# The second layer's tail in six matmuls a quarter, with the two row halves added afterwards

## The chip, the cores and the metric

The kernel runs on all 8 cores of one Trainium2 chip, each core on one image, with no exchange between them. The metric is the device time in microseconds of the slowest core. In the profile PE is TensorE (matmuls), PEld its weight loads, DVE is VectorE, ACT is ScalarE, POOL is GpSimd and SP is SyncE.

## The reference

Layer 0 of a "metaformer": channel layer norm, attention over the 1024 positions of a 32 x 32 image with 512 channels and 8 heads, a residual, then per token a small network on a few decoded features, whose rounded results are added to the token. Cut to what matters here, the network:

```
def _pipeline(h, W, b):                 # widths 160 -> 160 -> 160 -> 160, only outputs 100 and 101 are used
    for i in range(3):
        h = jnp.einsum('bspd,od->bspo', h, W[i]) + b[i]
        if i < 2:
            h = jax.nn.relu(h)
    return h

y_add = _pipeline(x_ge, Wa, ba)
y_sub = _pipeline(x_ge, Ws, bs)
y = where(m_add, y_add, where(m_sub, y_sub, x_ge))
```

Its results are rounded, so the kernel keeps them close to full precision.

## The kernel before, in words

**Stages.** A front (layer norm, values, first keys and queries), then 64 attention steps, then a back part, from about 285 us on, that projects the last rows, decodes the features and runs the network. The network works on 2048 columns (1024 tokens, two positions each), in four quarters of 512. The features of the first half of the tokens feed quarters 0 and 1, those of the second half quarters 2 and 3.

**Precision.** A product is taken from parts: a value is split into a high part (written in the format that TensorE multiplies fast, fp32r) and a low part, the rest. Weights times activations is then three matmuls: high x high, low x high, high x low. The two networks (add and sub) stand side by side: a layer's 160 outputs are 128 (the body) and 32 (the tail), and the two tails share one set of rows: 2 x 32 and 2 for a constant, in 64 columns or 66 rows.

**Letters of the back part.** Each engine walks a list, written out by hand in `BACK`, of steps (a letter and a number). No step is started before the one ahead of it in its own engine's list, and semaphores order the engines among each other. The same letter and number name one piece of work on all engines:

- F: transposes of the features F to FT; F2 and F3 (L809) need the second half's features. ScalarE copies them to FT (L1001).
- E: the first layer (L665), three pieces per quarter (E0 to E2 are quarter 0), into the banks ph. ScalarE writes the high part H1H (L1008), VectorE the low part H1L (L1319).
- I on TensorE, i on the others: the second layer's tail (L678 to L680), nine matmuls of 128x512 or 66x512 into the lower 64 rows of the bank pa[1]. i on ScalarE writes H2T's rows 0 to 63 (high part of the relu, L1013), i on VectorE its rows 64 to 127 (the low part, L1324).
- J: the second layer's body (L690 to L692), nine matmuls into pa[0]. ScalarE writes H2H (L1018), VectorE H2L (L1329). J of quarter q waits for H2L of quarter q-1.
- L: the third layer (L702 to L705), three matmuls into py from H2T, H2H, H2L; ScalarE copies the rows to YF (L1021). L3 is done token by token (L714).
- U7: transposes of the last row tile to token statistics (L799), VectorE's statistics (L1300), ScalarE's copy (L998). S1: their aggregate (L1119), K1: the root of the variance (ScalarE L911 and L913, VectorE L1091 to L1097).
- c1, C1: selection and decoding of the second half's features on VectorE (L1127 to L1181), ending with F (L1177). F frees also POOL's S1, the scaling of four tiles (L504).
- Y: transposes of YF (L827) and VectorE's results (L1188 to L1206). R: transposes of the output (L846), ScalarE's copy (L1026), then the store.

So on TensorE the order is ... E4 I0 U7 E5 J0 I1 J1 F2 F3 L0 E6 E7 L1 E8 R0 E9 E10 I2 E11 R1 J2 Y0 I3 J3 R2 L2 R3 R4 R5 Y1 L3 R6 R7. On VectorE, before: ... E3 E4 i0 U7 S1 E5 K1 J0 c1 C1 i1 J1 E6 E7 E8 E9 E10 i2 E11 J2 Y0 i3 J3 Y1 R7. On ScalarE, before: ... E3 E4 i0 E5 U7 K1 J0 c1 i1 J1 F2 F3 L0 E6 E7 L1 E8 R0 E9 E10 E11 i2 J2 R1 i3 R2 J3 L2 R3 ...

The tail of quarter q may be written over in pa[1] when VectorE has read quarter q-1's (`b_tail2lo`). `W1T` holds the tail's weights, high and low part as neighbours in memory.

Of the kernel before, what the change touches and what calls it, by code (L numbers as in the profile page):

```python
# [13 lines left out]
P = 128  # L14
# [39 lines left out]

    "b_bias", "b_ohi", "b_olo", "b_olo_pool", "a_otop", "a_half", "b_y", "b_res", "b_tok", "b_copy", "b_stat", "b_aggr", "b_var", "b_root",
    "b_vec", "b_sel", "b_scale",
    "b_zero", "b_feat", "b_ft", "b_ftc", "b_l0", "b_h1hi", "b_h1lo", "b_l1tail", "b_l1", "b_tail2hi", "b_tail2lo",
    "b_h2hi", "b_h2lo", "b_l2", "b_yf", "b_yt", "b_add", "b_back", "b_out", "b_out_right", "b_store",
)

# [6 lines left out]
def build(nc, x, x_tokens, consts, wqk, wv, wo, bo_rep, ffn, out):  # L67
    ctx = ExitStack()
    with ctx:
# [66 lines left out]
        for n, name, shape, dt in (  # L136

                *((2 * KB * n, f"XT{n}", [P, C], F32) for n in range(ST)),
                (16 * KB, "raw_wv", [P, CT, C], F32), (24 * KB, "raw_q1", [P, CT, P], F32),
                (32 * KB, "WV", [P, 2, CT, C], F32R), (48 * KB, "ffn_raw", [P, FFN_COLS], F32),  # L140
                (54 * KB, "w0h", [NF, 3 * P], F32R), (56 * KB, "w0l", [NF, 3 * P], F32),

                (0, "PH0", [P, ST, 512], F32R), (16 * KB, "PL0", [P, ST, 512], F32R),
                (32 * KB, "PH1", [P, ST, 512], F32R), (48 * KB, "PL1", [P, ST, 512], F32R),
                (64 * KB, "PR0", [P, HW], F32), (68 * KB, "PR1", [P, HW], F32),
                (72 * KB, "OB0", [D, 512], F32), (74 * KB, "OB1", [D, 512], F32),
                (76 * KB, "HL", [P, 2, 512], F32R), (80 * KB, "QK", [P, 512], F32),
                (82 * KB, "raw_q0", [P, CT, P], F32),

                (76 * KB, "OHL2", [P, 2, CT, P], F32R), (80 * KB, "OHL3", [P, 2, CT, P], F32R),  # L150

                (64 * KB, "OTOP", [D, 512], F32),

                (0, "H1H0", [P, 3, 512], F32R), (6 * KB, "H1H1", [P, 3, 512], F32R),
                (12 * KB, "H1L0", [P, 3, 512], F32R), (18 * KB, "H1L1", [P, 3, 512], F32R),
                *((at * KB, f"{name}{k}", [P, 512], F32R) for k in range(2)
                  for at, name in zip((24, 26, 28) if k == 0 else (52, 54, 56), ("H2H", "H2L", "H2T"))),
                (32 * KB, "FT", [NF, 2 * HW], F32R), (40 * KB, "YF", [8, 2 * HW], F32)):
            M[name] = nc.alloc_sbuf_tensor_at(name, shape, dt, offset=base + n)
# [86 lines left out]
BACK = {  # L246
    "tensor": """X0 F0 F1 U6 E0 E1 E2 O14 O15 E3 E4 I0 U7 E5 J0 I1 J1 F2 F3 L0 E6 E7 L1 E8 R0 E9 E10 I2
        E11 R1 J2 Y0 I3 J3 R2 L2 R3 R4 R5 Y1 L3 R6 R7""",
    "scalar": """c0 H7 X15 F0 F1 H8 U6 E0 E1 E2 E3 E4 i0 E5 U7 K1 J0 c1 i1 J1 F2 F3 L0 E6 E7 L1 E8
        R0 E9 E10 E11 i2 J2 R1 i3 R2 J3 L2 R3 R4 R5 R6 R7""",  # L250
    "vector": """c0 C0 O6 X15 H8 U6 E0 E1 E2 O7 E3 E4 i0 U7 S1 E5 K1 J0 c1 C1 i1 J1 E6 E7 E8 E9 E10 i2
        E11 J2 Y0 i3 J3 Y1 R7""",
    "gpsimd": """S0 S1""",
}

# [287 lines left out]
def tensor_program(pe, order, S, M, B):  # L543
# [126 lines left out]
    def second_layer_tail(q):  # L670
        if q == 0:
            pe.wait_ge(S["a_o"], 2 * HEADS)
        else:
            pe.wait_ge(S["b_tail2lo"], q)
        for k, K in enumerate(rows):
            pe.wait_ge(S["b_h1lo"], 3 * q + k + 1)
            high, low = W1T[0:K, k, 0, :], W1T[0:K, k, 1, :]
            pe.matmul(pa[1][0:D, :], high, H1H[q % 2][0:K, k, :], start=(k == 0), stop=False)  # L678
            pe.matmul(pa[1][0:D, :], low, H1H[q % 2][0:K, k, :], start=False, stop=False)
            mm = pe.matmul(pa[1][0:D, :], high, H1L[q % 2][0:K, k, :], start=False, stop=(k == 2))  # L680
        mm.then_inc(S["b_l1tail"], 1)

    def second_layer(q):
# [168 lines left out]
def scalar_program(act, order, S, M, B):  # L852
# [74 lines left out]
    for kind, n in order:  # L927
# [55 lines left out]
        elif kind == "H":  # L983

            if n < 2:
                act.wait_ge(S["a_proj"], PROJECTED - NCH * (1 - n))
            elif n == 2:
                act.wait_ge(S["a_qk"], 16 * QK_DMAS * PROJECTED)
            elif n != 5:
                act.wait_ge(S["b_y"], {3: 1, 4: 2, 6: 3, 7: 6, 8: 6}[n])  # L990
            t, half = O_ORDER[min(n, 7)]
            act.wait_ge(S["a_o"], 4 * t + 3 + half if t < CT - 1 else (14, 15, 16)[max(n - 6, 0)])
            here, there = pair_rows(OHL, OT, n)
            act.activation(here[0], there, ACT.Copy).then_inc(S["b_ohi"], 1)
        elif kind == "U":
            t, half = O_ORDER[n]
            act.wait_ge(S["b_tok" if n < 6 else "b_stat"], n + 1)
            act.activation(half_image(M, t, half), row_bank(B, n)[:, :], ACT.Copy).then_inc(S["b_copy"], 1)  # L998
        elif kind == "F":
            act.wait_ge(S["b_ft"], n + 1)  # L1000
            act.activation(M["FT"][:, n * 512:(n + 1) * 512], feature_bank(B, n)[0:NF, :], ACT.Copy).then_inc(S["b_ftc"], 1)  # L1001
        elif kind == "E":
            q, m = divmod(n, 3)
            act.wait_ge(S["b_l0"], n + 1)
            if q >= 2:
                act.wait_ge(S["b_l1tail"], q - 1)
                act.wait_ge(S["b_l1"], q - 1)
            act.activation(M["H1H"][q % 2][:, m, :], ph[m][:, :], ACT.Relu).then_inc(S["b_h1hi"], 1)  # L1008
        elif kind == "i":
            act.wait_ge(S["b_l1tail"], n + 1)  # L1010
            if n >= 2:
                act.wait_ge(S["b_l2"], n - 1)
            act.activation(M["H2T"][n % 2][0:D, :], pa[1][0:D, :], ACT.Relu).then_inc(S["b_tail2hi"], 1)  # L1013
        elif kind == "J":
            act.wait_ge(S["b_l1"], n + 1)
            if n >= 2:
                act.wait_ge(S["b_l2"], n - 1)
            act.activation(M["H2H"][n % 2][:, :], pa[0][:, :], ACT.Relu).then_inc(S["b_h2hi"], 1)  # L1018
        elif kind == "L":
            act.wait_ge(S["b_l2"], n + 1)  # L1020
            act.activation(M["YF"][:, n * 512:(n + 1) * 512], py[0:8, :], ACT.Copy).then_inc(S["b_yf"], 1)  # L1021
        elif kind == "R":
            t, half = R_ORDER[n]
            act.wait_ge(S["b_back"], n + 1)
            cs = slice(0, 2 * P if n == 7 else 4 * P)
            act.activation(half_image(M, t, half)[:, cs], channel_bank(B, n)[:, cs], ACT.Copy)\  # L1026
               .then_inc(S["b_out"], 1)
# [9 lines left out]
def vector_program(dve, order, S, M, B):  # L1037
# [188 lines left out]
    for kind, n in order:  # L1226
# [89 lines left out]
        elif kind == "E":  # L1316
# [2 lines left out]
            dve.scalar_tensor_tensor(out=M["H1L"][q % 2][:, m, :], in0=ph[m][:, :], scalar=0.0,  # L1319
                                     in1=f32(M["H1H"][q % 2][:, m, :]), op0=ALU.max, op1=ALU.subtract)\  # L1320
               .then_inc(S["b_h1lo"], 1)
        elif kind == "i":
            dve.wait_ge(S["b_tail2hi"], n + 1)
            dve.scalar_tensor_tensor(out=M["H2T"][n % 2][D:P, :], in0=pa[1][0:D, :], scalar=0.0,  # L1324
                                     in1=f32(M["H2T"][n % 2][0:D, :]), op0=ALU.max, op1=ALU.subtract)\
               .then_inc(S["b_tail2lo"], 1)
        elif kind == "J":
# [84 lines left out]
```

## Time and profile before

| what | value |
|---|---|
| three runs, slowest core | 336.97, 338.54, 339.14 us, median 338.54 |
| the profiled execution's own time | 337.87 us |
| its span on the slowest core (core 7) | 335.9 us |
| spans of the cores | 334.0 to 335.9 us |
| granted TensorE clock, mean by core | 0.991 to 0.997 |
| busy: TensorE, VectorE, ScalarE, POOL | 321.0, 257.4, 222.6, 132.4 us |

The time of an execution is that of its span and some 2 us around it. The stretch that the change touches lies between 300 and 330 us of the span. A matmul in the timelines is shown with a modelled end (about 0.39 us) and overlaps the next; what it costs is the distance to the next start.

### The profile page before, as it was taken

How to read it: one execution, taken by the hardware profiler on the slowest of the kernel's cores; microseconds unless marked ns; L12 is line 12 of the kernel's file. 1: busy time of each engine (PE TensorE's matmuls, PEld its weight loads, DVE VectorE, ACT ScalarE, POOL GpSimd, SP SyncE). 2: the span in 40 equal slices, each digit the busy share in tenths (PEclk: the TensorE clock that was granted, in tenths of full speed). 3: DMA queues.
4: the chain of work that ended last, by engine and by line, in shares of the span. 5: the costliest groups of instructions: out<-in, count | busy, mean ns of one | idle time of the engine just before them, and what ended most of it. 6: DMA issues, size and time to landing. Idle time of an engine off the chain costs nothing.

```text
span 335.9 us, 4904 instructions; the slowest of 8 cores (334.0 to 335.9 us)
## 1 busy us (share of the span) xinstructions
PE 321.0 (96%) x1690; PEld 259.2 (77%) x1690; DVE 257.4 (77%) x508; ACT 222.6 (66%) x408; POOL 132.4 (39%) x129
## 2 busy tenths in 40 slices
PE   8699999999999999999999999989999999999994
PEld 7587878787878788888888888868788877666573
DVE  2578648978787778878878788898979798978553
ACT  1466436767676786876868868896666575455733
POOL 0213115342743552663554534484653443330300
PEclk9899999999999999999999999999999999999999
DMA  6921033003313124411410333348000000000004
GB/s 138 345 84 32 0 96 95 0 2 94 94 33 94 38 60 125 96 31 32 111 46 1 96 94 125 96 109 239 1 0 2 0 2 0 0 3 0 31 32 187
DMA packets 12312, 22.35 MB, mean 67 GB/s; under 512 B 1280, under 2 KB 3456, under 8 KB 12160
## 3 DMA queue, kind: packets, MB, share of 16 engines
q1 hardware_dynamic: 12288, 22.05, 24.4%
q8 instruction: 13, 0.21, 0.3%
q14 instruction: 11, 0.09, 0.1%
HBM read 9.46 MB, written 2.10 MB: 34 GB/s over the span
## 4 chain that ended last, share of the span: by engine, by line
PE 77%; DVE 12%; DMA 5%; ACT 4%; issue 2%; SPq 0%; POOL 0%; ACTq 0%
PE pT L585 15%; PE pJ L557 9%; PE pO L601 8%; PE pO L602 8%; PE pS L574 8%; PE pS L575 8%; PE pJ L635 6%; PE pv L773 4%; DMA X<-in_x_tokens 3%; DVE PL L1078 2%; PE pq L557 2%; DMA KHL<-KHL 2%; ACT OB L874 1%; DVE OT L1062 1%; DVE OT L1061 1%
## 5 line engine op out<-in xcount | busy, mean ns | idle before, releaser
L457 POOL TENSOR_SCALAR PR<-PR,rinv 128x1024 f32<-128x1024 f32 x64 | 72.0, 1126 | 115.7 <-DVE rinv L1052 115.7
L1078 DVE TENSOR_TENSOR PL<-pT,PH 128x512 fp32r<-128x512 f32 x128 | 82.2, 684 | 23.1 <-ACT PH L896 22.3
L896 ACT ACTIVATE PH<-pT 128x512 fp32r<-128x512 f32 x128 | 69.6, 596 | 42.3 <-PE pT L585 42.0
L1048 DVE TENSOR_REDUCE nmax<-pS 128x1 f32<-128x1024 f32 x64 | 78.0, 1219 | 12.1 <-PE pS L575 11.8
L865 ACT ACTIVATE PR<-pS,nmax 128x1024 f32<-128x1024 f32 x64 | 71.6, 1119 | 2.0 <-DVE nmax L1048 1.5
L585 PE MATMUL pT<-consts,PR 128*128 128x128 f32 x512 | 67.3, 274 | 3.5 <-DVE PL L1078 2.4
L585 PEld LDWEIGHTS pT<-consts,PR 128*128 128x128 f32 x512 | 58.7, 141 | 14.7 <-issue 4.8
L574 PE MATMUL pS<-KHL,QS 128*128 128x512 f32 x128 | 50.7, 396 | 0.1
L575 PE MATMUL pS<-KHL,QS 128*128 128x512 f32 x128 | 50.3, 393 | 0.0
L601 PE MATMUL pO<-PH,VS 128*128 128x512 f32 x120 | 48.7, 406 | 0.5 <-DVE OT L1062 0.5
L602 PE MATMUL pO<-PL,VS 128*128 128x512 f32 x120 | 47.3, 394 | 0.0
L557 PE MATMUL pJ<-XH,WQ 128*128 128x512 f32 x96 | 29.2, 414 | 0.0
L574 PEld LDWEIGHTS pS<-KHL,QS 128*128 128x128 f32 x128 | 24.0, 188 | 5.8 <-DMA KHL<-KHL 0.5
L575 PEld LDWEIGHTS pS<-KHL,QS 128*128 128x128 f32 x128 | 24.0, 188 | 5.4
L601 PEld LDWEIGHTS pO<-PH,VS 128*128 128x128 f32 x120 | 22.6, 188 | 5.2 <-issue 0.7
L602 PEld LDWEIGHTS pO<-PL,VS 128*128 128x128 f32 x120 | 22.6, 188 | 4.4
L773 PE MATMUL pv<-WV,XH 128*128 128x512 f32 x64 | 18.5, 416 | 0.0
L635 PE MATMUL pJ<-XL,OHL 128*128 128x512 f32 x64 | 17.8, 406 | 0.6 <-DVE OHL L1288 0.4
L557 PEld LDWEIGHTS pJ<-XH,WQ 128*128 128x128 f32 x96 | 16.3, 189 | 2.1
L463 POOL TENSOR_TENSOR HL<-QK,HL 128x512 fp32r<-128x512 f32 x11 | 14.2, 1288 | 4.5 <-ACT HL L906 4.5
L557 PE MATMUL pJ<-XL,WQ 128*128 128x512 f32 x48 | 14.9, 409 | 0.0
L874 ACT ACTIVATE OB<-pO,consts 64x512 f32<-64x512 f32 x15 | 10.3, 685 | 6.8 <-PE pO L602 6.6
(208 smaller groups left out, 453.1 us busy)
## 6 DMA issues: line engine op xcount, KB each, us to landing
KHL<-HL SPq DMA_DIRECT2D x22, 256.0 KB, 3.5
QS<-HL SPq DMA_DIRECT2D x22, 128.0 KB, 3.1
X<-in_x_tokens SPq DMA_DIRECT2D x4, 512.0 KB, 10.1
raw_q<-in_wqk SPq DMA_DIRECT2D x8, 256.0 KB, 3.7
raw_wv<-in_wv SPq DMA_DIRECT2D x2, 512.0 KB, 9.9
KHL<-KHL SPq DMA_DIRECT2D x2, 512.0 KB, 4.8
raw_image<-in_wo SPq DMA_DIRECT2D x1, 1024.0 KB, 7.4
X<-in_x SPq DMA_DIRECT2D x2, 512.0 KB, 7.2
```

Source lines behind the costliest of these rows:

```text
L457: pool.tensor_scalar(PR[g % 2][:, :], PR[g % 2][:, :], M["rinv"][:, g:g + 1], 1.0, ALU.mult, ALU.mult)\
L557: mm = pe.matmul(bank[:, :], W[:, w, k, :], xx[:, k, chunk * 512:(chunk + 1) * 512], start=(n == 0), stop=(n == len(passes) - 1))
L574: pe.matmul(pS[g % 2][:, cs], q, KHL[h % 2][:, 0, cs], start=True, stop=False)
L575: mm = pe.matmul(pS[g % 2][:, cs], q, KHL[h % 2][:, 1, cs], start=False, stop=True)
L585: mm = pe.transpose(pT[half][:, k * P:(k + 1) * P], PR[g % 2][:, kb * P:(kb + 1) * P], ident)
L601: pe.matmul(bank[:, :], v, PH[ck % 2][:, kb, :], start=(kb == 0), stop=False)
L602: mm = pe.matmul(bank[:, :], v, PL[ck % 2][:, kb, :], start=False, stop=(kb == ST - 1))
L635: mm = pe.matmul(pJ[:, :], OHL[t][:, z, k, :], WO[w][:, k, :], start=(m == 0), stop=(m == 11))
L865: act.activation(PR[g % 2][:, :], pS[g % 2][:, :], ACT.Exp, bias=nmax[:, g:g + 1], accum_out=rsum[:, g:g + 1]).then_inc(S["a_exp"], 1)
L896: act.activation(PH[ck % 2][:, 4 * half:4 * half + 4, (g % 4) * P:(g % 4 + 1) * P], pT[half][:, :].rearrange("p (k n) -> p k n", k=4), ACT ...
L1048: dve.tensor_reduce(nmax[:, g:g + 1], pS[g % 2][:, :], AX.X, ALU.max, negate=True).then_inc(S["a_max"], 1)
L1078: dve.tensor_tensor(PL[ck % 2][:, ks, qs], pT[half][:, :].rearrange("p (k n) -> p k n", k=4), f32(PH[ck % 2][:, ks, qs]), ALU.subtract).th ...
```

## The change

The tail's high and low weights, 64 columns each, are given to TensorE as one weight tile of 128 columns. One matmul with H1H then writes high x high to rows 0 to 63 of pa[1] and low x high to rows 64 to 127. With the high x low matmul (rows 0 to 63) that makes two for each of the three row groups: six instead of nine a quarter. The two halves are added afterwards by a new step k: ScalarE copies rows 64 to 127 to SBUF (TLOW), VectorE adds rows 0 to 63 to it, into SBUF (TSUM0 or TSUM1). Step i reads TSUM instead of pa[1]. The next quarter's tail waits for the sum (`b_tail2sum`) instead of for i. In the lists k takes i's old place, and i goes further back: on ScalarE i0 behind U7, i1 behind F3, i2 behind R1, i3 behind k3; on VectorE i0 behind K1, i1 behind J1, i2 behind E11, i3 behind k3. The three new tiles lie in memory that the attention steps have left by then.

```diff
@@ -149,7 +149,8 @@
 
                 (76 * KB, "OHL2", [P, 2, CT, P], F32R), (80 * KB, "OHL3", [P, 2, CT, P], F32R),
 
-                (64 * KB, "OTOP", [D, 512], F32),
+                (64 * KB, "OTOP", [D, 512], F32), (66 * KB, "TLOW", [D, 512], F32),
+                (68 * KB, "TSUM0", [D, 512], F32), (70 * KB, "TSUM1", [D, 512], F32),
 
                 (0, "H1H0", [P, 3, 512], F32R), (6 * KB, "H1H1", [P, 3, 512], F32R),
                 (12 * KB, "H1L0", [P, 3, 512], F32R), (18 * KB, "H1L1", [P, 3, 512], F32R),
@@ -246,10 +247,10 @@
 BACK = {
     "tensor": """X0 F0 F1 U6 E0 E1 E2 O14 O15 E3 E4 I0 U7 E5 J0 I1 J1 F2 F3 L0 E6 E7 L1 E8 R0 E9 E10 I2
         E11 R1 J2 Y0 I3 J3 R2 L2 R3 R4 R5 Y1 L3 R6 R7""",
-    "scalar": """c0 H7 X15 F0 F1 H8 U6 E0 E1 E2 E3 E4 i0 E5 U7 K1 J0 c1 i1 J1 F2 F3 L0 E6 E7 L1 E8
-        R0 E9 E10 E11 i2 J2 R1 i3 R2 J3 L2 R3 R4 R5 R6 R7""",
-    "vector": """c0 C0 O6 X15 H8 U6 E0 E1 E2 O7 E3 E4 i0 U7 S1 E5 K1 J0 c1 C1 i1 J1 E6 E7 E8 E9 E10 i2
-        E11 J2 Y0 i3 J3 Y1 R7""",
+    "scalar": """c0 H7 X15 F0 F1 H8 U6 E0 E1 E2 E3 E4 k0 E5 U7 i0 K1 J0 c1 k1 J1 F2 F3 i1 L0 E6 E7 L1 E8
+        R0 E9 E10 E11 k2 R1 i2 J2 k3 i3 R2 J3 L2 R3 R4 R5 R6 R7""",
+    "vector": """c0 C0 O6 X15 H8 U6 E0 E1 E2 O7 E3 E4 k0 U7 S1 E5 K1 i0 J0 c1 C1 k1 J1 i1 E6 E7 E8 E9 E10 k2
+        E11 i2 J2 Y0 k3 i3 J3 Y1 R7""",
     "gpsimd": """S0 S1""",
 }
 
@@ -671,13 +672,15 @@
         if q == 0:
             pe.wait_ge(S["a_o"], 2 * HEADS)
         else:
-            pe.wait_ge(S["b_tail2lo"], q)
+            pe.wait_ge(S["b_tail2sum"], q)
         for k, K in enumerate(rows):
             pe.wait_ge(S["b_h1lo"], 3 * q + k + 1)
-            high, low = W1T[0:K, k, 0, :], W1T[0:K, k, 1, :]
-            pe.matmul(pa[1][0:D, :], high, H1H[q % 2][0:K, k, :], start=(k == 0), stop=False)
-            pe.matmul(pa[1][0:D, :], low, H1H[q % 2][0:K, k, :], start=False, stop=False)
-            mm = pe.matmul(pa[1][0:D, :], high, H1L[q % 2][0:K, k, :], start=False, stop=(k == 2))
+            high, both = W1T[0:K, k, 0, :], W1T[0:K, k, :, :].rearrange("p z n -> p (z n)")
+            if k == 2:
+                pe.matmul(pa[1][0:D, :], high, H1L[q % 2][0:K, k, :], start=False, stop=False)
+            mm = pe.matmul(pa[1][:, :], both, H1H[q % 2][0:K, k, :], start=(k == 0), stop=(k == 2))
+            if k < 2:
+                pe.matmul(pa[1][0:D, :], high, H1L[q % 2][0:K, k, :], start=False, stop=False)
         mm.then_inc(S["b_l1tail"], 1)
 
     def second_layer(q):
@@ -1006,11 +1009,16 @@
                 act.wait_ge(S["b_l1tail"], q - 1)
                 act.wait_ge(S["b_l1"], q - 1)
             act.activation(M["H1H"][q % 2][:, m, :], ph[m][:, :], ACT.Relu).then_inc(S["b_h1hi"], 1)
+        elif kind == "k":
+            act.wait_ge(S["b_l1tail"], n + 1)
+            if n >= 1:
+                act.wait_ge(S["b_tail2sum"], n)
+            act.activation(M["TLOW"][:, :], pa[1][D:P, :], ACT.Copy).then_inc(S["b_tail2low"], 1)
         elif kind == "i":
-            act.wait_ge(S["b_l1tail"], n + 1)
+            act.wait_ge(S["b_tail2sum"], n + 1)
             if n >= 2:
                 act.wait_ge(S["b_l2"], n - 1)
-            act.activation(M["H2T"][n % 2][0:D, :], pa[1][0:D, :], ACT.Relu).then_inc(S["b_tail2hi"], 1)
+            act.activation(M["H2T"][n % 2][0:D, :], M[f"TSUM{n % 2}"][:, :], ACT.Relu).then_inc(S["b_tail2hi"], 1)
         elif kind == "J":
             act.wait_ge(S["b_l1"], n + 1)
             if n >= 2:
@@ -1319,9 +1327,14 @@
             dve.scalar_tensor_tensor(out=M["H1L"][q % 2][:, m, :], in0=ph[m][:, :], scalar=0.0,
                                      in1=f32(M["H1H"][q % 2][:, m, :]), op0=ALU.max, op1=ALU.subtract)\
                .then_inc(S["b_h1lo"], 1)
+        elif kind == "k":
+            dve.wait_ge(S["b_tail2low"], n + 1)
+            if n >= 2:
+                dve.wait_ge(S["b_tail2lo"], n - 1)
+            dve.tensor_tensor(M[f"TSUM{n % 2}"][:, :], pa[1][0:D, :], M["TLOW"][:, :], ALU.add).then_inc(S["b_tail2sum"], 1)
         elif kind == "i":
             dve.wait_ge(S["b_tail2hi"], n + 1)
-            dve.scalar_tensor_tensor(out=M["H2T"][n % 2][D:P, :], in0=pa[1][0:D, :], scalar=0.0,
+            dve.scalar_tensor_tensor(out=M["H2T"][n % 2][D:P, :], in0=M[f"TSUM{n % 2}"][:, :], scalar=0.0,
                                      in1=f32(M["H2T"][n % 2][0:D, :]), op0=ALU.max, op1=ALU.subtract)\
                .then_inc(S["b_tail2lo"], 1)
         elif kind == "J":
```

## Rows read from the trace of the kernel before

**Rows 1.** The page's first part: TensorE's busy us, share of the span, instructions.
```profile
PE 321.0 (96%) x1690; PEld 259.2 (77%) x1690; DVE 257.4 (77%) x508; ACT 222.6 (66%) x408; POOL 132.4 (39%) x129
```

**Rows 2.** The chain of waits from 300 us on: start us, us, what.
```profile
302.39 0.60 ACT H2T L1013
...
309.88 0.47 DVE F L1177 x2
...
330.75 1.59 issue
```

**Rows 3.** TensorE's timeline, same stretch: start us, us, instruction [idle before, releaser].
```profile
305.33 0.40 PE L678 MATMUL pa<-H1H,W1T 128*64 128x512 f32 x1
...
307.43 0.47 PE L690 MATMUL pa<-H1H,W1H 128*128 128x512 f32 x1
...
310.40 0.61 PE L809 MATMUL pl<-consts,F 128*32 128x128 f32 x4 [0.65 <-DVE F L1177]
...
312.91 0.47 PE L702 MATMUL py<-H2T,W2S 128*128 128x512 f32 x1
...
321.38 0.45 PE L678 MATMUL pa<-H1H,W1T 128*64 128x512 f32 x1
...
323.51 0.40 PE L690 MATMUL pa<-H1H,W1H 128*128 128x512 f32 x1
...
325.59 0.60 PE L846 MATMUL pr<-consts,X 128*128 128x128 f32 x4
```

**Rows 4.** Weight loads of tile pa: ns min/median/max, first and last start.
```profile
L678 PEld LDWEIGHTS pa<-H1H,W1T x12: 133/134/135, 300.0 to 322.6; 128*64 128x64 f32 x8, 66*64 66x64 f32 x4
...
L690 PEld LDWEIGHTS pa<-H1H,W1H x12: 186/188/190, 303.1 to 324.7; 128*128 128x128 f32 x8, 66*128 66x128 f32 x4
```

**Rows 5.** Instructions of line 906: ns min/median/max.
```profile
L906 ACT ACTIVATE HL<-QK x11: 632/633/636, 73.5 to 203.8; 128x512 fp32r<-128x512 f32 x11
```

**Rows 6.** ScalarE's timeline from 300 us on.
```profile
305.52 0.20 ACT L911 ACTIVATE b_r<-b_ev 128x4 f32<-128x4 f32 x1 [0.27 <-DVE b_ev L1084]
...
311.05 0.59 ACT L1001 ACTIVATE FT<-pl 32x512 fp32r<-32x512 f32 x1 [0.67 <-PE pl L809]
311.54 0.57 ACT L1001 ACTIVATE FT<-pr 32x512 fp32r<-32x512 f32 x1
```

**Rows 7.** VectorE's timeline, same stretch.
```profile
298.22 1.89 DVE L1319 SCALAR_TENSOR_TENSOR H1L<-ph,H1H 128x512 fp32r<-128x512 f32 x3 [1.16 <-ACT H1H L1008]
...
303.73 0.89 DVE L1300 BATCH_NORM_STATS2 b_stats<-pr 128x6 f32<-128x128 f32 x4
...
306.59 0.16 DVE L1097 SCALAR_TENSOR_TENSOR b_nb<-b_mv,b_r 128x4 f32<-128x4 f32 x1
306.67 0.69 DVE L1329 SCALAR_TENSOR_TENSOR H2L<-pa,H2H 128x512 fp32r<-128x512 f32 x1
...
310.43 0.68 DVE L1324 SCALAR_TENSOR_TENSOR H2T<-pa,H2T 64x512 fp32r<-64x512 f32 x1
311.15 0.69 DVE L1329 SCALAR_TENSOR_TENSOR H2L<-pa,H2H 128x512 fp32r<-128x512 f32 x1
```

**Rows 8.** POOL's timeline at 250 us and from 300 us on.
```profile
249.91 1.30 POOL L475 TENSOR_TENSOR raw_image<-raw_image,bo_all 128x512 f32<-128x512 f32 x1
...
310.54 3.02 POOL L504 TENSOR_SCALAR raw_image<-raw_image,r,b_nb 128x512 f32<-128x512 f32 x4 [11.00 <-DVE F L1177]
```

**Rows 9.** VectorE's timeline at 250 us.
```profile
250.69 1.07 DVE L1288 TENSOR_TENSOR OHL<-OT,OHL 128x512 fp32r<-128x512 f32 x1
```

**Rows 10.** Stretches: us, busy us of each engine, then granted clock, DMA share, GB/s.
```profile
10.00:15.00 5.00, 2.67 (x17) 2.37 (x17) 1.96 (x5) 3.09 (x5) 2.51 (x2) 0.85 1.05 377
...
332.30:333.20 0.90, 0.63 (x4) 0.42 (x4) 0.19 (x1) 0.38 (x1) 0.00 (x0) 1.00 0.69 264
```

**Rows 11.** TensorE's timeline from 12 us on.
```profile
12.33 1.10 PE L744 MATMUL pq<-consts,X 128*128 128x128 f32 x8 [2.89 <-DMA X<-in_x_tokens]
...
14.89 2.04 PE L773 MATMUL pv<-WV,XH 128*128 128x512 f32 x4
```

More of the change, by code:

```diff
@@ L56 @@
     "b_vec", "b_sel", "b_scale",
-    "b_zero", "b_feat", "b_ft", "b_ftc", "b_l0", "b_h1hi", "b_h1lo", "b_l1tail", "b_l1", "b_tail2hi", "b_tail2lo",
+    "b_zero", "b_feat", "b_ft", "b_ftc", "b_l0", "b_h1hi", "b_h1lo", "b_l1tail", "b_tail2low", "b_tail2sum", "b_l1", "b_tail2hi", "b_tail2lo",
     "b_h2hi", "b_h2lo", "b_l2", "b_yf", "b_yt", "b_add", "b_back", "b_out", "b_out_right", "b_store",
```

## The prediction

> **What bounds the kernel now.** I read the page first. TensorE (PE in the profile) is busy for 321.0 us, 96% of the span [rows 1], but the page cannot say what the second layer's tail is worth: that work stands only in the last 36 us. So I went on to the chain of waits from 300 us on, where the reader should look for the places at which the chain leaves TensorE. It does so once for long: from 302.39 to 310.35 us it runs through ScalarE's and VectorE's work (the tail's high and low parts, the statistics of the last row tile, the root, H2L, the features of the second half) and comes back with F [rows 2]. From there to 330.75 it is nearly all TensorE. Then the four engines' timelines of that stretch, to see who queues behind whom. Two more things stand in TensorE's timeline. J1 begins at 307.43, right when H2L of quarter 0 is written (306.67 + 0.69), and F2 begins at 310.40 after 0.65 us of idleness that F ends [rows 3, 7]. So quarters 0 and 1 run in the shade of VectorE, and quarters 2 and 3 are TensorE's own path.
>
> **What is removed.** Three matmuls a quarter. In quarter 3 the nine take from 321.38 to 323.51, 2.13 us; the nine of J3 behind them, with 128 output columns, take 2.08 to 325.59 [rows 3]. So the columns make no difference, and one matmul is 0.233 us (the first of a run some more). The wider weights load in 0.188 instead of 0.134 us [rows 4], which still lies under a matmul of 0.233. So 3 x 0.233 = 0.70 us a quarter, 2.8 us in all, if it all counted.
>
> **What is added.** Per quarter: one ScalarE copy of rows 64 to 127 (k), one VectorE add (k), and both halves of "i" now read SBUF. The ScalarE copy is taken at L1013's 0.60 [rows 2]. "i" on ScalarE goes from PSUM to SBUF as its source; the nearest row is the copy QK to HL, 0.633 [rows 5], so I take 0.63 and 0.53 to the next start (0.49 between neighbours now, 311.05 to 311.54 [rows 6]). On VectorE the add and the new "i" keep the 0.68 of L1324. To the next start L1324 needs 0.72 (310.43 to 311.15) where L1319 with 128 rows needs 0.60 (three in 1.89, the last of them about 0.69) [rows 7]; those are the ends for the add, and I take 0.72, its own 64 rows being nearest. The Trainium skill (VectorE: DVE Perf Modes, "Two Vector instructions with no wait between them") puts such a hold down to a change of the half that is written; by that the add, which stays in rows 0 to 63, is not held. It would make the sum of quarter 0 below 0.12 us better.
>
> **Quarter 0.** Tail sum I0 ends 0.70 earlier. k on ScalarE at 301.69, the add at 302.31, and behind it the statistics of U7 at 303.03 instead of 303.73: -0.70 [rows 7]. U7's copy on ScalarE follows 0.92 later at 303.95, then the new i0 at 304.44, and it is queued ahead of the root K1. K1's logarithm, at 305.52 now behind b_ev [rows 6], could start at 304.82, but starts only at 304.44 + 0.53 = 304.97, so the root is done 0.55 earlier than now, not 0.70. On VectorE b_nb goes to 306.04, and between it and H2L now stands i0 of VectorE, 0.72. H2L: 306.67 - 0.55 + 0.72 = 306.84, +0.17. The ends are +0.05 (add not held) and +0.25. Behind H2L are queued the selection c1 and the features C1 without a wait on TensorE: F2 at 310.57, +0.17. Meanwhile TensorE has gained 0.70 twice and gives it back: I1 starts at 304.63 instead of 305.33 [rows 3] and ends near 306.1, J1 waits for H2L until about 307.6, an idle stretch of 1.4 us, and F2 waits for F. Quarters 0 and 1 bring nothing; they cost 0.17.
>
> **Quarter 1.** Its k on ScalarE (about 307) is free. Its add stands behind C1, at 310.6, and is done by 311.3. i1 on ScalarE has been moved behind F2 and F3, whose copies start now at 311.05 and 311.54 [rows 6], then at 311.22 and 311.71. So i1 runs from 312.20 to 312.83, i1 of VectorE from 312.87 to 313.55, and L1 on TensorE, which waits for it, starts at 313.61 instead of 312.91 [rows 3]. That is +0.70 (0.17 inherited, 0.53 new), where i1 of VectorE is over at 311.11 now [rows 7]. This is the new wait of the change. Behind i1 on ScalarE stand L0's copy and E6, E7 (+0.5 + 0.17 each), which are needed only by E9 and by I2's later steps, about 1 us later.
>
> **Quarters 2 and 3.** I2 begins 0.70 late and is 0.70 shorter: E11, J2 and Y0 stand where they stand now. k2 takes the place of i2 on both engines (behind E11 on ScalarE); its sum, due near 320.0, is wanted by I3 only at 321.4. i2 then falls in VectorE's gap ahead of J2's low part and is wanted at L2, 326. I3 is 0.70 shorter and nothing catches J3 (H2L of quarter 2 is there at 322.2, J3 starts at 322.9), R2, L2 or L3 (the last sum and i3 are over near 326.1, L3 starts near 328.1). The outputs' transposes and the stores follow: the end moves by 0.17 + 0.53 - 0.70 - 0.70 = -0.70 us. POOL's scaling begins when F is there and ends near 313.7, far ahead of the rows that want it.
>
> **A port between VectorE and POOL.** The new i1 of VectorE reads two SBUF tensors while POOL scales its four tiles from 310.54 (then 310.71) on. What the rows show: with POOL at L475 from 249.91 to 251.21, VectorE's L1288, issued at 250.69, took 1.07 us, 0.39 more than the 0.68 of such a shape [rows 8, 9]. It so began its work at 251.08, 0.13 before POOL's end. Now i1 is ready at 312.87. POOL's third tile runs from about 312.22 to 312.98, so by the same 0.13 it lets go at 312.85, and the fourth starts at 312.97. i1 falls into that crack of 0.12 us and would cost nothing; that is my forecast, by a narrow margin. If the fourth tile is ahead of it, it waits until 313.61. The Trainium skill (SBUF — State Buffer, "SBUF: two separate sides") says that a VectorE op with two SBUF inputs and a GpSimd op that reads SBUF lock each other out for a whole instruction, whoever is first. By that rule, the trace's 1.07 agrees, and the first rival below is what it would do here.
>
> **The rivals.** (a) i1 is locked out by the fourth tile: it starts at 313.61 and ends at 314.29, L1 at 314.35, +1.44 instead of +0.70. The end is then at +0.04: no change. For it: four POOL tiles stand back to back (3.02 us for four [rows 8]), so their queue may never let go. Against: the crack is there in the timings. (b) Quarters 0 and 1 pay too, up to -2.8 us: it would need H2L or F not to be what TensorE waits for; J1 and F2 both start right behind VectorE [rows 3, 7]. A part of it, 0.5 to 1 us, is possible if i1 on ScalarE gets ahead of what I think or the holds are shorter. (c) Slower: TensorE's clock. The change opens an idle stretch of 1.4 us ahead of J1 and keeps the 0.65 ahead of F2. The granted clock was 1.00 in the stretch from 332.30 on, right behind the last wait of the kernel, for which TensorE waited 1.59 us, and 0.85 in the stretch that holds 2.89 us of idleness before 12.33; four matmuls soon after, from 14.89, took 2.04 us, about twice the 0.233 each [rows 2, 10, 11]. The new gap is shorter than either. Were the clock to fall to its lower level, 1.2 GHz, there, J1's nine matmuls would take 2.1 us more, of which the wait for F hides 0.65: the end at -0.70 + 1.45 = +0.75. With F2 to E7 (2.4 us of matmuls) also at that level and L1's 0.70 of waiting as cover it is +2.4, so 339.3 to 340.9, about 340.1. (d) That the change doesn't do what it says (the six matmuls take the time of nine) has nothing for it: same rows, same count of streamed columns. Then the tail would cost +0.17 + 0.53 + 0.7 = +1.4 us, 339.9.
>
> **How the numbers follow.** The profiled execution took 337.87 us beside a span of 335.9, so by the sum 337.17. That execution lies 0.67 below the median of the three runs (338.54), and against that median the forecast is 338.54 - 0.70 = 337.8. Chances: forecast 0.50; (a) 0.30, 338.6; (b) in part or whole 0.11, 335.7 to 337.2; (c) 0.04; (d) and others 0.05. The three runs alone spread from 336.97 to 339.14, so the range is 336.3 to 339.2: it takes in (a), the small form of (b), the bounds of +0.05 to +0.25 and that spread. About 1% (3.4 us) is what a measurement of this kernel can tell from no change. Only all of (b), with luck, comes near -1%, and only the worst of (c) near +1%: faster 0.03, within 1% 0.94, slower 0.03.
>
> **What would show it.** The six matmuls of L678's loop 1.4 us from first to last in each quarter; J1 after an idle gap of about 1.4 us that H2L ends; F2 0.05 to 0.25 later than now, counted from I0's start; L1 with an idle gap of some 0.7 us in front, ended by i1's low part on VectorE; I3 to the end 0.70 closer. i1's own duration tells (a): 0.68 or about 1.4. POOL's fourth tile longer than 0.77 would show that i1 went first. I am wrong if F2 comes early (then ScalarE's or VectorE's order has slack that I missed), if L1 waits for something else, or if the granted clock leaves 1.00 after 306.

## The result and the profile after

The changed kernel took 339.97 us (median of 20 runs, lowest 337.56) beside 338.36 us of the kernel before on the same chip (20 runs, lowest 336.59). The ratio is 1.0047, with a 95% interval of 1.0025 to 1.0069: slower by some 1.6 us, where 0.7 us less was forecast. The profiled execution took 339.87 us, with a span of 336.8. Slow executions (a die over 1% longer than the other at a lower clock, or a time over 1.5% above the kernel's fastest; two of these 20) are left out of the ratios and of the counts over executions below, and the one profiled in experiment 1 is such an execution.

The cores show what no sum over one core can. First the span and mean granted TensorE clock of each core, after:

```profile
core 0: 334.0 us, clock 0.993
core 1: 336.3 us, clock 0.987
core 2: 336.8 us, clock 0.986
core 3: 336.9 us, clock 0.986
core 4: 333.9 us, clock 0.997
core 5: 333.8 us, clock 0.993
core 6: 334.0 us, clock 0.987
core 7: 333.1 us, clock 0.994
```

Three cores are some 3 us behind the rest. Two of them, 1 and 2, lost it in the stretch of the change. Core 3 lost it at the start of the kernel: its clock was 0.87 from 10 to 15 us and 0.79 from 15 to 20, and it reached I0 at 300.57 us, the others between 297.42 and 298.53. Some cores lose time there before the change as well (core 4's clock was 0.74 from 5 to 10 us). Core 3's stretch of the change is undisturbed, so in this execution a core without a fall there is as slow as one with. The first part of the page, after, to be set beside [rows 1], hardly moves:

```profile
PE 321.3 (95%) x1678; PEld 259.3 (77%) x1678; DVE 259.5 (77%) x512; ACT 224.7 (67%) x412; POOL 132.8 (39%) x129
```

Twelve matmuls are gone, and TensorE is busy as long as before. What the change does by its order is best read on core 3. TensorE's timeline there, to be set beside [rows 3] (times differ by when a core starts; read distances):

```profile
300.57 0.50 PE L681 MATMUL pa<-H1H,W1T 128*128 128x512 f32 x1
...
308.17 0.50 PE L693 MATMUL pa<-H1H,W1H 128*128 128x512 f32 x1 [1.37 <-DVE H2L L1342]
...
311.16 0.61 PE L812 MATMUL pl<-consts,F 128*32 128x128 f32 x4 [0.64 <-DVE F L1185]
...
314.17 0.50 PE L705 MATMUL py<-H2T,W2S 128*128 128x512 f32 x1 [0.60 <-DVE H2T L1337]
...
322.03 0.50 PE L681 MATMUL pa<-H1H,W1T 128*128 128x512 f32 x1
322.37 0.39 PE L683 MATMUL pa<-H1L,W1T 128*64 128x512 f32 x1
...
323.53 0.40 PE L693 MATMUL pa<-H1H,W1H 128*128 128x512 f32 x1
...
332.36 0.66 PE L849 MATMUL pr<-consts,raw_image 128*128 128x128 f32 x2 [1.58 <-issue]
```

There are three waits in six microseconds: J1's for H2L, F2's for F, and a new one, L1's for i1's low part. VectorE's timeline of core 3, to be set beside [rows 7]:

```profile
302.93 0.68 DVE L1334 TENSOR_TENSOR TSUM<-pa,TLOW 64x512 f32<-64x512 f32 x1 [0.50 <-ACT TLOW L1016]
303.53 0.87 DVE L1308 BATCH_NORM_STATS2 b_stats<-pr 128x6 f32<-128x128 f32 x4
...
306.51 0.16 DVE L1105 SCALAR_TENSOR_TENSOR b_nb<-b_mv,b_r 128x4 f32<-128x4 f32 x1
306.71 0.69 DVE L1337 SCALAR_TENSOR_TENSOR H2T<-TSUM,H2T 64x512 fp32r<-64x512 f32 x1
...
313.43 0.69 DVE L1337 SCALAR_TENSOR_TENSOR H2T<-TSUM,H2T 64x512 fp32r<-64x512 f32 x1 [1.06 <-ACT H2T L1021]
```

ScalarE's i1 ahead of it, and POOL's four tiles, to be set beside [rows 8]:

```profile
312.79 0.61 ACT L1021 ACTIVATE H2T<-TSUM 64x512 fp32r<-64x512 f32 x1
```
```profile
311.31 3.46 POOL L505 TENSOR_SCALAR raw_image<-raw_image,r,b_nb 128x512 f32<-128x512 f32 x4 [11.24 <-DVE F L1185]
```

Measured on every core in the same way, from I0's first matmul to F2, from F2 to L1, and from L1 to the transposes behind the last wait (where one value stands for several cores, they lie within 0.04 us of it, in the sum within 0.05):

| us | I0 to F2 | F2 to L1 | L1 to the last transposes | sum |
|---|---|---|---|---|
| before, all 8 cores | 10.34 | 2.51 | 19.41 | 32.24 to 32.30 |
| after, 6 cores | 10.55 | 3.01 | 18.18 | 31.74 |
| after, cores 1 and 2 | 10.55 | 3.00 | 21.21, 21.27 | 34.77, 34.82 |

So six cores gain 0.53 us, and two lose 2.5. Stretches of core 1 and then of core 4 show what tells them apart (us, busy us of each engine with the number of instructions, then the granted clock, DMA share, GB/s):

```profile
310.00:314.00 4.00, 3.41 (x13) 1.67 (x12) 2.42 (x4) 3.66 (x9) 2.05 (x3) 1.00 0.00 0
314.00:318.00 4.00, 4.00 (x11) 2.18 (x11) 1.54 (x3) 1.47 (x4) 0.00 (x0) 0.52 0.18 68
318.00:322.00 4.00, 4.00 (x15) 3.00 (x14) 1.97 (x3) 2.12 (x5) 0.00 (x0) 0.62 0.17 66
```
```profile
310.00:314.00 4.00, 3.40 (x16) 1.73 (x14) 2.25 (x4) 3.67 (x8) 2.67 (x3) 1.00 0.00 0
314.00:318.00 4.00, 4.00 (x18) 2.56 (x18) 1.98 (x3) 2.86 (x7) 0.00 (x0) 1.00 0.18 68
```

Core 1's clock is at its lower level, 1.2 GHz, for most of the time from 314 to 321 us. Its TensorE timeline:

```profile
308.45 0.61 PE L812 MATMUL pl<-consts,F 128*32 128x128 f32 x4 [0.62 <-DVE F L1185]
...
311.45 0.50 PE L705 MATMUL py<-H2T,W2S 128*128 128x512 f32 x1 [0.59 <-DVE H2T L1337]
...
314.03 0.67 PE L681 MATMUL pa<-H1H,W1T 128*128 128x512 f32 x1
314.50 0.63 PE L683 MATMUL pa<-H1L,W1T 128*64 128x512 f32 x1
...
320.96 0.43 PE L693 MATMUL pa<-H1H,W1H 66*128 66x512 f32 x1
```

From 314.50 on the matmuls stand 0.43 us apart where they stand 0.233 apart on a core at 2.4 GHz. The clock fell some 2.7 us after L1's wait (1.00 until 314.00, then 0.52 up to 318.00), with TensorE at work without a break by then. It fell well behind J1's longer wait: J1's own nine matmuls, F2 and L1 all ran at full speed.

### The profile page after: what moved, and what is told of

Same layout as the page of the kernel before. It is cut to its first block, busy times and chain, and to the rows that moved or that the text cites. A ratio compares the mean times of both kernels' runs of the same rounds, so it can differ in the third digit from the quotient of the medians.

```text
span 336.8 us, 4893 instructions; the slowest of 8 cores (333.1 to 336.9 us)
## 1 busy us (share of the span) xinstructions
PE 321.3 (95%) x1678; PEld 259.3 (77%) x1678; DVE 259.5 (77%) x512; ACT 224.7 (67%) x412; POOL 132.8 (39%) x129
## 4 chain that ended last, share of the span: by engine, by line
PE 78%; DVE 11%; ACT 5%; DMA 3%; issue 2%; SPq 0%; POOL 0%; ACTq 0%
PE pT L586 15%; PE pJ L558 9%; PE pO L602 8%; PE pO L603 8%; PE pS L576 8%; PE pS L575 8%; PE pJ L636 6%; PE pv L776 4%; DMA X<-in_x_tokens 3%; PE pq L558 2%; DVE PL L1086 2%; ACT OB L877 1%; DVE OT L1070 1%; DVE OT L1069 1%; PE pa L681 1%
## 5 line engine op out<-in xcount | busy, mean ns | idle before, releaser
L776 PE MATMUL pv<-WV,XH 128*128 128x512 f32 x64 | 17.6, 400 | 0.3 <-ACT XH L953 0.3
```

## The experiments

The first theory was that J1's new wait of 1.37 us lets the clock fall late, the rival that the short waits ahead of F2 and L1 do. Below, "fell" means a core whose granted clock dropped somewhere from J1 to the last quarter, "clean" one whose did not. All ratios are to the kernel before, in runs on the same chip; the 95% interval stands in brackets.

**1. Filling J1's wait.** Spare matmuls into the free bank py, D, stand ahead of J1:

```diff
-    "tensor": """... I0 U7 E5 J0 I1 J1 F2 F3 L0 ...
+    "tensor": """... I0 U7 E5 J0 I1 D5 J1 F2 F3 L0 ...
...
+    def fill(bank, h1h, count):
+        for _ in range(count):
+            pe.matmul(bank[:, :], W1H[:, 0, :], h1h[:, 0, :], start=True, stop=True)
...
+            fill(py, H1H[0], n)
```

> The changed kernel with five spare matmuls of 128x512 on TensorE between I1 and J1 (into the bank py, not used until L0), where it sits idle for 1.37 us waiting for H2L. They take 5 x 0.233 = 1.17 us, so they should move nothing by themselves. Theory (clock): the changed kernel's work is 0.5 us shorter than before on a core whose clock holds; the time is lost on single cores that fall to half clock about 314 us into the span, because TensorE is thinly used between 306 and 314. Then more work here makes the kernel faster: no or fewer cores with matmuls 0.43 us apart between 312 and 322, ratio to before 0.997 to 1.000 instead of 1.0047. Rival (work): the loss lies in what ScalarE and VectorE were given; the fill changes nothing there and the ratio stays near 1.005. Rival (the small gaps ahead of F2 and L1 decide, not this one): cores still fall as often, ratio 1.003 to 1.005.

Measured: 340.81 us, 1.0059 [1.0024, 1.0095]; three of eight cores fell (0, 2 and 3). J1's wait is down to 0.20 us, and the ratio is no better than the change's. Core 3, its stretches with the columns as above, and the waits in its TensorE timeline:

```profile
310.00:314.00 4.00, 3.40 (x14) 1.78 (x13) 2.08 (x4) 3.66 (x9) 2.38 (x3) 0.99 0.00 0
314.00:318.00 4.00, 4.00 (x9) 1.84 (x8) 1.87 (x3) 1.47 (x3) 0.00 (x0) 0.50 0.18 68
318.00:322.00 4.00, 4.00 (x12) 3.13 (x12) 1.97 (x3) 2.42 (x4) 0.00 (x0) 0.50 0.17 66
322.00:326.00 4.00, 4.00 (x16) 2.52 (x16) 1.92 (x8) 0.60 (x1) 0.00 (x0) 0.50 0.00 0
```
```profile
305.79 0.50 PE L693 MATMUL pa<-H1H,W1H 128*128 128x512 f32 x1 [0.20 <-DVE H2L L1353]
308.78 0.61 PE L823 MATMUL pl<-consts,F 128*32 128x128 f32 x4 [0.64 <-DVE F L1196]
311.79 0.50 PE L705 MATMUL py<-H2T,W2S 128*128 128x512 f32 x1 [0.60 <-DVE H2T L1348]
```

Two cores (2 and 3) took 37.76 and 37.75 us for the tail, where clean ones took 31.72: a fall can last long enough to cost 6.0 us. This execution took 343.12 us. The theory that J1's wait is the cause falls here.

**2. Filling all three.** D5 ahead of J1, D2 ahead of F2, and two spare matmuls into pa[1], G2, ahead of L1.

```diff
-    "tensor": """... I1 J1 F2 F3 L0 E6 E7 L1 E8 ...
+    "tensor": """... I1 D5 J1 D2 F2 F3 L0 E6 E7 G2 L1 E8 ...
```

> As the one before, and also two spare matmuls behind J1 (ahead of F2, idle 0.64 us) and two ahead of L1 (idle 0.60 us, into pa[1] after its sum is taken). Each pair takes 0.47 us, inside its gap. Theory (clock): no core falls in the tail at all, ratio 0.996 to 0.999, the slowest core some 334.5 to 335.5 us long. If the gap ahead of J1 alone decides, this one equals the one before. Rival (work): ratio near 1.005, and if a pair runs over its gap, up to 0.2 us more.

Measured: 338.44 us, 1.0005 [0.9975, 1.0035]. No core fell; all took 31.71 to 31.75 us. The 0.53 us that the change saves on a clean core is there on all cores, though the interval is too wide to show it, and the ratio lies above what was expected. The profiled execution took 339.81 us all the same, since cores 3 and 6 lost time at the start of the kernel (I0 at 301.49 and 302.01 us). Beside experiment 1, measured on the same chip, the median is 2.4 us lower.

**3. A longer wait at J1.** VectorE does one more add ahead of H2L:

```diff
-    "vector": """... K1 i0 J0 c1 C1 k1 ...
+    "vector": """... K1 i0 g0 J0 c1 C1 k1 ...
+            dve.tensor_tensor(M["TSUM1"][:, :], M["TSUM0"][:, :], M["TSUM0"][:, :], ALU.add)
```

> The changed kernel with one more VectorE addition (64x512, into a tile not in use) between i0 and H2L of quarter 0, so that J1, F and all behind them come 0.6 to 0.72 us later and TensorE's idle time ahead of J1 grows from 1.37 to about 2.0 us. By work alone the kernel is 0.6 to 0.7 us longer than the changed one: ratio to before about 1.0067. Theory (clock): most cores fall to half clock for some us, each at a cost of about 3 us, so that nearly every run has one: ratio 1.010 to 1.015. Rival (work): 1.006 to 1.007.

Measured: 340.48 us, 1.0077 [1.0043, 1.011], less than the theory had and more than the longer wait alone. J1 waits 1.93 to 1.97 us. On five cores the clock falls right there, from 0.3 us ahead of J1's start (core 2, the first two fences) to 1.3 us behind it (core 1, the third), and on none behind L1.

```profile
306.00:310.00 4.00, 4.00 (x13) 3.12 (x14) 3.51 (x20) 0.23 (x1) 0.89 (x2) 0.61 0.00 0
```
```profile
305.98 0.80 PE L693 MATMUL pa<-H1H,W1H 128*128 128x512 f32 x1 [1.96 <-DVE H2L L1344]
```
```profile
309.91 0.50 PE L693 MATMUL pa<-H1H,W1H 128*128 128x512 f32 x1 [1.96 <-DVE H2L L1344]
...
311.53 0.63 PE L693 MATMUL pa<-H1H,W1H 66*128 66x512 f32 x1
```

Each of the five took 33.06 to 33.13 us against 32.32 on the three clean ones: only 0.75 us, since the wait for F swallows most of it. So J1's wait can drop the clock when it is longer; at 1.37 us no fall began at it on any of 24 profiled cores (after, 5, 9). What this profile shows, 0.05 us more than before on a clean core and 0.75 for a fall, is far from the 2.6 us of the ratio: where the other executions lost the rest is not shown.

**4. i0 later, i1 earlier.** In the changed kernel, i0 is no longer ahead of H2L: it stands behind c1 on ScalarE and behind C1 on VectorE. i1 of ScalarE stands between F2 and F3 instead of behind both:

```diff
-    "scalar": """... U7 i0 K1 J0 c1 k1 J1 F2 F3 i1 L0 ...
+    "scalar": """... U7 K1 J0 c1 i0 k1 J1 F2 i1 F3 L0 ...
-    "vector": """... K1 i0 J0 c1 C1 k1 ...
+    "vector": """... K1 J0 c1 C1 i0 k1 ...
```

> The changed kernel with i moved: i0 on VectorE behind C1 instead of ahead of H2L, on ScalarE behind c1 instead of ahead of the root; i1 on ScalarE between F2's and F3's copies instead of behind both. Theory: F and F2 come 0.72 + 0.12 = 0.8 us earlier than in the changed kernel; TensorE's idle time ahead of J1 shrinks to about 0.6 us; L1 waits no longer or 0.1 us. On a core whose clock holds the kernel is 0.8 + 0.4 = 1.2 us shorter than the changed one. With the gap halved, cores seldom fall: ratio to before 0.993 to 0.997. Rival (clock falls from the thin stretch, not from this gap): ratio 0.997 to 1.001 with falls still seen. Rival (L0, which needs i0's low part, becomes the wait): F2 early but L0 idle 0.1 to 0.3 us.

Measured: 342.0 us, 1.0111 [1.0059, 1.0162], the slowest of all, where a gain was expected. The clean tail is 30.9 us as expected, 0.84 shorter than the change's. But L1's wait did not close: it grew to 0.79 and now YF ends it, ScalarE's copy of L0's result, which stands behind i1 and F3 on ScalarE. So this kernel did not do what it was made for, and its expectation failed with it. Core 4 fell, from 311.3 to some 321.5 us, and took 35.49. The profiled execution (338.41 us) is the fastest of the six, so it shows less than the usual loss:

```profile
309.87 0.47 PE L705 MATMUL py<-H2T,W2S 128*128 128x512 f32 x1 [0.79 <-ACT YF L1029]
```
```profile
310.00:314.00 4.00, 4.00 (x12) 2.15 (x13) 2.39 (x4) 3.39 (x7) 0.82 (x2) 0.66 0.07 27
```

**5. Filling L1's wait alone.** The changed kernel with G2 and nothing else:

```diff
-    "tensor": """... F3 L0 E6 E7 L1 E8 ...
+    "tensor": """... F3 L0 E6 E7 G2 L1 E8 ...
```

> The changed kernel with two spare matmuls ahead of L1 alone (into pa[1], 0.47 of the 0.60 us idle there); the waits ahead of J1 (1.37) and F2 (0.64) stay. The last four runs showed cores falling with the wait ahead of J1 filled (three of eight) and none in the eight profiled cores with all three filled, so the stretch from F2 to E8 carries it. Theory (the new wait ahead of L1 is what makes that stretch thin enough): no or hardly any falls, ratio to before 0.998 to 1.001, and from I0's start to the last transposes 31.7 us on every core. Rival (the wait ahead of F2, which the kernel before has too, weighs as much): falls on one core in eight, ratio 1.003 to 1.006.

Measured: 339.19 us, 1.0022 [0.9995, 1.005], between the two expectations. The 0.53 us of a clean core alone would give 0.9984, just below the interval, so this ratio does not prove by itself that L1's wait carries the loss. The profiled execution is plainer: no core fell, all took 31.69 to 31.77 us, with J1's wait of 1.37 and F2's of 0.62 still open. Core 1, where L1 (311.10) now follows the spare matmuls at once:

```profile
305.11 0.50 PE L693 MATMUL pa<-H1H,W1H 128*128 128x512 f32 x1 [1.37 <-DVE H2L L1353]
308.09 0.61 PE L823 MATMUL pl<-consts,F 128*32 128x128 f32 x4 [0.62 <-DVE F L1196]
...
310.42 0.73 PE L732 MATMUL pa<-H1H,W1H 128*128 128x512 f32 x2
311.10 0.50 PE L705 MATMUL py<-H2T,W2S 128*128 128x512 f32 x1
```

**6. The wait without the change.** The kernel before, nine matmuls a quarter and all, only with i1 moved back as the change moves it:

```diff
-    "scalar": """... K1 J0 c1 i1 J1 F2 F3 L0 ...
-    "vector": """... c1 C1 i1 J1 E6 ...
+    "scalar": """... K1 J0 c1 J1 F2 F3 i1 L0 ...
+    "vector": """... c1 C1 J1 i1 E6 ...
```

> The kernel before (nine matmuls a quarter, no step k) with one thing of the change: i1 behind F3 on ScalarE and behind J1 on VectorE. L1 then waits for it: 0.5 us later, F2 not later, 0.1 us earlier at most 0.7 since VectorE's H2L of quarter 1 is not in front of F. From I0's start to the last transposes 32.3 + 0.5 = 32.8 us on a core whose clock holds: ratio 1.0015 from that alone. Theory (the thin stretch F2 to E8 lets cores fall): single cores at 35.8 or more, ratio 1.005 to 1.008, though not one matmul was removed. Rival (it takes the six matmuls too, or the long wait ahead of J1): no falls, ratio 1.001 to 1.002.

Measured: 339.7 us, 1.005 [1.0027, 1.0074], the change's own loss with no matmul removed. Two of eight cores fell; L1 waits 0.56 us. Core 1:

```profile
309.14 0.61 PE L809 MATMUL pl<-consts,F 128*32 128x128 f32 x4 [0.63 <-DVE F L1177]
...
312.11 0.50 PE L702 MATMUL py<-H2T,W2S 128*128 128x512 f32 x1 [0.56 <-DVE H2T L1324]
```
```profile
314.00:318.00 4.00, 4.00 (x11) 2.07 (x11) 1.98 (x3) 1.69 (x4) 0.00 (x0) 0.60 0.17 66
```

A clean core took 32.73 us here, 0.46 more than before. The ratio is worth 1.7 us, so most of it is more than a clean core pays; the two cores that fell took 34.28, 2.0 more than before, where 35.8 or more had been expected.

**7. Real work in L1's wait.** Experiment 4 with E8 and R0 ahead of L1, on TensorE and ScalarE:

```diff
-    "tensor": """... L0 E6 E7 L1 E8 R0 E9 ...
+    "tensor": """... L0 E6 E7 E8 R0 L1 E9 ...
```

> The changed kernel with i0 and i1 moved as in the run before last (30.9 us from I0 to the last transposes on a core whose clock held) and with E8 and R0 ahead of L1 on TensorE and ScalarE, so that the wait ahead of L1 (0.79 us there) lies under work that is there anyway. Work alone: 30.9 - 0.7 = 30.2 us, 2.0 us shorter than before. Theory: with L1's wait gone and J1's at 0.4 us, falls become as rare as before: ratio 0.993 to 0.996. Rival (F2's wait of 0.65 and J1's of 0.4 are enough): falls stay, ratio 0.998 to 1.004.

Measured: 336.08 us, 0.9958 [0.9931, 0.9986]: faster than the kernel before, as expected. No core fell, all took 30.56 us, where 30.2 had been expected. L1 (310.09) starts without a wait, while J1 and F2 still wait 0.40 and 0.65:

```profile
303.90 0.50 PE L693 MATMUL pa<-H1H,W1H 128*128 128x512 f32 x1 [0.40 <-DVE H2L L1342]
306.89 0.61 PE L812 MATMUL pl<-consts,F 128*32 128x128 f32 x4 [0.65 <-DVE F L1185]
...
310.09 0.47 PE L705 MATMUL py<-H2T,W2S 128*128 128x512 f32 x1
```

**8. The same with the other waits filled.** Experiment 7 with `I1 D1 J1 D2 F2` on TensorE.

> The same, with one spare matmul ahead of J1 (0.23 of 0.4 us) and two ahead of F2 (0.47 of 0.65 us). Work alone gives the same 30.2 us. Theory: no falls in the tail, ratio 0.992 to 0.995, at or under the kernel without the spare matmuls. Rival: the spare matmuls cost what they take, 0.2 to 0.7 us more, with no fewer falls.

Measured: 336.77 us, 0.9954 [0.9924, 0.9984], a little above the ratio expected; no core fell, 30.57 us. Filling the waits of J1 and F2 adds nothing once L1's is closed.

**9. The cover alone.** The changed kernel with i0 and i1 where the change puts them, and only E8 and R0 ahead of L1.

> The changed kernel with E8 and R0 ahead of L1 on TensorE and ScalarE, nothing else moved: the long wait ahead of J1 (1.37 us) and the one ahead of F2 stay, the one ahead of L1 (0.60) lies under work that is there anyway. Theory (L1's new wait thins the stretch F2 to E8 and lets single cores fall to half clock): 31.73 - 0.4 to 0.6 = 31.1 to 31.3 us from I0 to the last transposes on every profiled core, falls as rare as in the kernel before, ratio 0.996 to 0.999. Rival (J1's wait or the six matmuls matter as much): single cores at 34 or more in the profile and a ratio of 1.001 to 1.005.

Measured: 337.59 us, 0.9973 [0.9946, 1.0]. No core fell, all took 31.19 us as expected. J1's wait of 1.38 and F2's of 0.64 stand as in the changed kernel. This one reordering turns 1.0047 into 0.9973 (measured on another chip, each beside the kernel before), some 2.5 us. A clean core is 0.55 us shorter; the rest is left for cores that no longer fall, which is argued from the profile and not measured by itself.

**10. Six matmuls, nothing else.** The kernel before with its own order and steps, and the low weights' matmul left out of the tail (so the product of low weights and high activations is missing from the result):

```diff
-            pe.matmul(pa[1][0:D, :], low, H1H[q % 2][0:K, k, :], start=False, stop=False)
```

> The kernel before with the three matmuls of low weights left out of the tail and nothing put in their place, so the product of low weights and high values is missing from the sum. It prices the step k and the moved i: TensorE's six matmuls with the lists of before. Each quarter counts in full, since VectorE's work behind I0 comes 0.70 us earlier too: F2 at 10.34 - 0.70 us behind I0, L1 2.51 behind F2, the rest 19.43 - 1.40, in all 29.5 to 30.2 us instead of 32.27. TensorE's wait ahead of J1 becomes 0.7, the one ahead of F2 stays at 0.65, L1's at 0.1. Theory (wait ahead of L1): falls rare, ratio 0.992 to 0.995. Rival (fewer matmuls alone make the stretch thin): falls on one core in eight or more, ratio 0.997 to 1.001.

Measured: 337.36 us, 0.9956 [0.993, 0.9983], where 0.992 to 0.995 was expected. All cores took 30.18 us, none fell. Against the change's clean 31.74 this prices the step k and the moved i at 1.56 us. L1 has no wait here, since i1 stands early; J1 waits 0.51 and F2 0.61.

**All taken together.** Profiled cores with L1's wait open (after, 1, 4, 6; 32 cores): 8 fell, all of them 1.4 to 2.7 us behind L1's start; without experiment 1 it is 5 of 24. With L1's wait closed or absent and J1's not over 1.38 us (before, 2, 5, 7, 8, 9, 10; 56 cores): none. Each kernel was profiled once, so the other executions matter as much. A core's span was above 338 us in 12 of 144 cases after the change and in 7 of 88, 7 of 40 and 6 of 96 in experiments 1, 4 and 6; it was so in 5 of 640 for the kernel before and in none of 560 in 2, 5, 7, 8, 9 and 10 (in 4 of 56 in experiment 3). Experiments 2 and 5, with 192 of these 560 cases, have the change's own clean time, so the spans of their cores can be compared with the change's. The mean granted clock tells less: it was below 0.984 in 18 of 144 cases after the change, in 14 of 640 for the kernel before, in 14 of 88, 9 of 40 and 7 of 96 in 1, 4 and 6, and in 10 of 560 in the others. Such a mean also catches falls at the kernel's start, and misses some in the tail (cores 1 and 2 after the change had 0.987 and 0.986). The time is that of the slowest of eight cores, so a fall on one core in four can lengthen most executions.

## Why the prediction was wrong

The forecast was for less time, and the time went up. By its own steps:

- **Removed.** Six matmuls of a quarter stand in 1.50 us (322.03 to 323.53), the nine in 2.13: 0.63 a quarter, not 0.70. The first of a run with the wide weights is 0.34 from its neighbour, where the first with narrow ones took 0.29. From L1 on the change gains 1.23 (19.41 to 18.18) where the prediction has 1.40.
- **Quarter 0.** F2 comes 0.21 us later, 10.55 against 10.34; forecast 0.17, between 0.05 and 0.25. The add gives VectorE free after 0.60 (302.93 to 303.53). The prediction took 0.72 by its 64 rows and named 0.60 as the other end. The Trainium skill (VectorE: DVE Perf Modes, "Two Vector instructions with no wait between them") ties a hold to a change of the partitions at which the output starts, and the add keeps them; the 0.60 agrees with it. But i0 starts 0.20 after b_nb (306.51 to 306.71) where H2L started 0.08 after it [rows 7], which takes 0.12 back; the prediction put this term at nothing. i0 writes from row 64 on and b_nb from row 0, so by the same rule i0 is held until b_nb is done, and the trace agrees: 306.51 + 0.16 is 306.67.
- **J1's wait.** 1.37 us, H2L ends it; forecast 1.4.
- **Quarter 1.** L1 waits 0.60 us for i1's low part, 3.01 against 2.51 from F2: a further 0.50, forecast 0.53 (and some 0.7 for the idle gap itself). The mechanism was right, and the size nearly so.
- **The crack between POOL's tiles.** VectorE's i1 takes 0.69 us and is never held up; POOL's four tiles take 3.46 instead of 3.02. So VectorE went first and POOL paid, as the prediction has it. Rival (a) did not occur. In experiments 4 and 7, with i0 also beside POOL's tiles, POOL took 4.01 to 4.03 and VectorE still 0.68 to 0.71. The Trainium skill (SBUF — State Buffer, "SBUF: two separate sides") has whoever starts first hold the lock for a whole instruction; the 0.44 us agrees in who waits, and a back-to-back queue of POOL's did not keep VectorE out.
- **The sum.** On a clean core +0.21 + 0.50 - 1.23 = -0.52 (-0.53 measured), where -0.70 was forecast. That part held with its last term 0.17 too large. Rivals (b) and (d) did not occur.
- **The step that failed is in rival (c): "The new gap is shorter than either", and with it the chance of 0.04.** It looked at one gap, the longest (J1's 1.4 us), compared it with 1.59 and 2.89, and so found next to no danger; and it placed a possible fall at J1. The runs show that place innocent at this length (experiments 1, 5 and 9) and another one guilty: the new wait of 0.60 ahead of L1, 3 us behind F2's 0.62 to 0.65. Both are short, and [rows 3] holds F2's alone. The prediction had L1's wait with nearly its right size as "the new wait of the change" and put it into the sum as time only. What a fall behind it costs is 3.05 us in the change and 1.55 to 6.0 in experiments 1, 4 and 6, two to nine times the 0.70 of the forecast. That rival (c)'s time, about 340.1, lies near the measured 339.97 is luck: it has the fall at J1, and on the one core of the sum, where the falls came behind L1 and on two cores of eight.
- **One core for eight.** The sum was made on one core's path and taken over to the time of the slowest of eight. With an event that strikes some cores and not others this fails even where the path is right: six of eight cores did what was forecast to 0.17 us.

What stays open: why two cores fall and six with the same waits, to a few hundredths, don't. Counted from their own first instruction, the cores reach this stretch up to 3.2 us apart (J1 at 304.97 on core 7, at 308.17 on core 3), and the fall may hang on when the waits come, but no run here set that. How long a fall lasts is open too. Whether L1's wait does it alone or needs F2's ahead of it is not shown: no run closes F2's and leaves L1's open. The share of the 1.6 us that single falls make can't be split exactly from losses at the kernel's start, which vary by themselves.

## What to carry to other kernels

Count a new wait of the busy engine twice: once as time, once as what it may do to the granted clock, and do not judge the second by its length alone: here 0.60 us, coming behind another 0.62, did what 1.37 us did not. Read every core, since the slowest one sets the time and a core that loses 3 us in one case of four can outweigh half a microsecond won on all. Where a wait can't be removed, put work ahead of the waiting step that is due anyway: moving two steps ahead of L1 made a clean core 0.55 us shorter, and the ratio went from 1.0047 to 0.9973.

## What the runs showed of the hardware that was not expected

- The clock of single cores fell to 1.2 GHz behind waits of 0.62 and 0.59 us with 2.4 us of matmul work between them, after a further 2.7 us in which TensorE worked without a break (core 1 above), and not behind a single wait of 1.37 us some 6 us earlier. A single wait of 1.93 to 1.97 us did drop it, on five of eight cores (experiment 3). The Trainium skill (TensorE: Matmul & The Clock Gate, "A second HAM failure mode: psum-queue depth-cycling") tells of frequent micro-idles between groups of matmuls that make the clock swing. The falls here agree with it in that short waits sufficed; here the clock fell once on a core and not again and again.
- Spare matmuls in a wait cost nothing on a clean core: 31.69 to 31.77 us with them (experiments 2 and 5), 31.74 without.
- At the last wait of 1.58 us the clock does not always hold. The last transposes of core 3 took 0.66 us for two, above; on core 4 they took 0.41. The prediction read [rows 10] as a clock that holds there, which is right for core 7, the one that it read. In the same execution core 0's clock was 0.53 from 330.00 to 331.00 us, right behind this wait. So the trace on hand held a fall next to a wait of this length, on a core that was not read. Core 4's line after, then core 0's before:

```profile
330.24 0.41 PE L849 MATMUL pr<-consts,raw_image 128*128 128x128 f32 x2 [1.58 <-issue]
```
```profile
330.00 0.61 PE L846 MATMUL pr<-consts,raw_image 128*128 128x128 f32 x2 [1.58 <-issue]
```
